# Placing rows stream by stream and looping VectorE's first and fourth attention

### What does this kernel compute?

```python
x = x + _L0_xattn_ref(ctx_1024, _layernorm(x, axis=-1), W0, W1, mask)
x = x + _L0_ffn_ref(_layernorm(x, axis=-1), router_w, w1, b1, w2, b2)
...
x = x + _L3_xattn_ref(_layernorm(x, axis=-1), ctx_1024, ctx_1024, mask, Wq_w, Wq_b, Wk_w, Wk_b)
x = x + _L3_ffn_ref(_layernorm(x, axis=-1), gate_w, w1, b1, w2, b2)

def _L0_xattn_ref(context, mem0, W0, W1, mask):      # u = mem0
    for W in (W0, W1):
        key_ = einsum('bpd,md->bpm', u, W)
        w = softmax(where(m, neg_inf, einsum('bpm,blm->bpl', key_, context)))
        u = u + einsum('bpl,bld->bpd', w, context)
...
def _L3_xattn_ref(query, key, value, mask, ...):
    q = query @ Wq_w.T + Wq_b; k = key @ Wk_w.T + Wk_b
    return softmax(where(mask == 0, -1e9, q @ k.T * scale)) @ value
```

### Which lines change?

In both attentions TensorE counts each stream's four tiles by themselves (`count_group`), and VectorE makes a stream's positions (`placed`) after the next stream's choice of experts, with a running end per expert that it adds up; GpSimd waits for one stream at a time. The positions of attention 0's first turn are now made in that turn. VectorE's two turns become a loop in attention 0 and in attention 3. In attention 3 each round adds the experts' outputs to its own rows at its beginning; in attention 0 the statistics of the second turn's rows are computed in both rounds. ScalarE takes the roots for the normalization as the first step of a turn, ahead of the turned context (attention 0) or the keys (attention 3). Left out of the diff are declarations of tiles and semaphores, and most of the removed lines, which stand in the kernel above.

```diff
...
+        def count_group(pe, out_, chosen):
+
+            def columns(hot, first, last):
+                return hot[:, first:last, :].rearrange("p t e -> p (t e)")
+            for k, hot in enumerate(chosen):
+                pe.matmul(out_[:, 0:G * E], tri[:, :], columns(hot, 0, G), start=(k == 0), stop=True, skip_group_check=True)
+                for d in range(1, G):
+                    pe.matmul(out_[:, d * E:G * E], ones[:, :], columns(hot, 0, G - d), start=False, stop=True, skip_group_check=True)
+                for j in range(G):
+                    ins = pe.matmul(out_[:, G * E:(G + 1) * E], ones[:, :], columns(hot, j, j + 1), start=False, stop=True, skip_group_check=True)
+            return ins
+
+        def spread_first(pool, SS, i, w):
+            pool.wait_ge(SS[w].act.sem, SS[w].ACT.at(i, "tail_kept"))
+            pool.wait_ge(first_positions.sem, i * W + w + 1)
+            spread_choice(pool, i, w, 0)
+
+        def spread_choice(pool, i, w, k):
+            for t in range(w * G, (w + 1) * G):
+                pool.indirect_dma_start(xfirst, bass.IndirectOffsetOnAxis(ap=first_spots[:, i, k, t:t + 1], axis=0), ROWS[:, i * N + t, :], None).then_inc(first_rows_spread[w].sem, 16)
+
+        def spread_second(pool, i, w):
+            pool.wait_ge(first_rows_spread[w].sem, (2 * i + 1) * 16 * G)
+            at = slice(i * N + w * G, i * N + (w + 1) * G)
             pool.tensor_copy(ROWS.bitcast(U32)[:, at, P], odd_number[:, at]).then_inc(second_choices.sem, 1)
-            pool.wait_ge(second_choices.sem, 2 * i + half + 1)
+            pool.wait_ge(second_choices.sem, i * W + w + 1)
+            spread_choice(pool, i, w, 1)
 
         def attention_0():
...
                     pool.tensor_copy(bsp[:, 2, :], bres[:, 1, :]).then_inc(bias_split_made.sem, 1)
                     with pool.Fori(0, TURNS - 1) as i:
                         weave(body(w, i, SS[w], T[w], True) for w in range(W))
-                    kept_and_placed(pool, SS, 0)
-                    spread_first(pool, 0, 0, 0)
+                    spread_first(pool, SS, 0, 0)
+                    spread_first(pool, SS, 0, 1)
                     weave(body(w, TURNS - 1, SS[w], T[w], False) for w in range(W))
-                    spread_first(pool, 0, 0, 1)
-                    for half in range(2):
-                        second_choice(pool, 0, half)
-                        spread_first(pool, 0, 1, half)
-                    kept_and_placed(pool, SS, 1)
-                    for half in range(2):
-                        spread_first(pool, 1, 0, half)
-                    for half in range(2):
-                        second_choice(pool, 1, half)
-                        spread_first(pool, 1, 1, half)
+                    for w in range(W):
+                        spread_second(pool, 0, w)
+                        if w + 2 < W:
+                            spread_first(pool, SS, 0, w + 2)
+                    for w in range(2):
+                        spread_first(pool, SS, 1, w)
+                    for w in range(W):
+                        spread_second(pool, 1, w)
+                        if w + 2 < W:
+                            spread_first(pool, SS, 1, w + 2)
 
                 @block.tensor
                 def _(pe):
...
-                        if w == 0:
-                            pe.wait_ge(first_places_read.sem, i + 1)
+                        pe.wait_ge(first_places_read.sem, i * W + (w + 1))
                         for h, b_ in ((0, B_), (1, A_)):
                             ins = pe.matmul(b_[:, :], wsmall[:, h, :], flat(group(CTT, g)), start=True, stop=True)
                         ins.then_inc(S.pe.sem, S.PE.tick("keys"))
...
-                        for half, lhs in enumerate((tri, ones)):
-                            for k in range(2):
-                                ins = pe.matmul(T[0]["B"][:, half * N * E:(half + 1) * N * E], lhs[:, :], hot[:, k, :, :].rearrange("p t e -> p (t e)"), start=(k == 0), stop=(k == 1))
-                        ins.then_inc(first_places.sem, 1)
-                    pe.wait_ge(first_places_read.sem, TURNS + 1)
+                            count_group(pe, T[w]["B"], [hot[:, k, w * G:(w + 1) * G, :] for k in range(2)]).then_inc(first_places.sem, 1)
+                    pe.wait_ge(first_places_read.sem, (TURNS + 1) * W)
                     pe.wait_ge(weights_b.sem, weights_b.value)
                     pe.wait_ge(loaded.sem, loaded.value)
                     for i in range(TURNED):
...
                         g, A_, B_ = i * W + w, t["A"], t["B"]
+                        if w == 0:
+                            roots_by_log(act, i, 0, st)
                         act.wait_ge(S.pe.sem, S.PE.at(i, "turn_ctx"))
                         act.copy(flat(group(CTT, g)), A_[:, :]).then_inc(S.act.sem, S.ACT.tick("ctx_turned"))
                         yield
...
                         act.copy(t["keys"][:, 0, :], B_[:, :])
                         act.copy(t["keys"][:, 1, :], A_[:, :]).then_inc(S.act.sem, S.ACT.tick("keys_kept"))
                         yield
-                        if w == 0:
-                            roots_by_log(act, i, 0, st)
                         for h in range(2):
                             act.wait_ge(S.pe.sem, S.PE.at(i, f"turn_u{h}"))
                             act.copy(flat(t["uT"][:, :, :]), B_[:, :]).then_inc(S.act.sem, S.ACT.tick(f"u_turned{h}"))
...
                     def here(i, w):
                         dve.wait_ge(x_loaded[w].sem, i * 16 + 16)
 
...
-                    dve.sem_inc(first_places_read.sem, 1)
+                    def placed(i, w):
+                        own, B_ = slice(w * G, (w + 1) * G), T[w]["B"]
+                        dve.wait_ge(first_places.sem, i * W + (w + 1))
+                        ch.link(dve.tensor_tensor(place[:, own, :], B_[:, 0:G * E].rearrange("p (j e) -> p j e", e=E), ends0[:, :].unsqueeze(1).to_broadcast([P, G, E]), ALU.add))
+                        dve.tensor_tensor(ends0[:, :], ends0[:, :], B_[:, G * E:(G + 1) * E], ALU.add).then_inc(first_places_read.sem, 1)
+                        ch.link(dve.tensor_tensor(picked[:, :, own, :], hot[:, :, own, :], place[:, own, :].unsqueeze(1).to_broadcast([P, 2, G, E]), ALU.mult))
+                        ch.link(dve.tensor_reduce(spot_f[:, :, own], picked[:, :, own, :], AX.X, ALU.add))
+                        dve.tensor_copy(first_spots[:, bass.ds(i, 1), :, own].rearrange("p i k t -> p (i k) t"), spot_f[:, :, own]).then_inc(first_positions.sem, 1)
+                    dve.sem_inc(first_places_read.sem, W)
+                    dve.tensor_scalar(odd_number[:, :], row_number[:, :], 2.0, 1.0, ALU.mult, ALU.add)
+                    ch.link(dve.tensor_scalar(region[:, :], iota8[:, :], float(REGION), None, ALU.mult))
+                    dve.tensor_copy(ends0[:, :], region[:, :])
                     for _ in next_rows(dve, ch, 0, st, here, (W,)):
                         pass
-                    for i in range(TURNS):
+                    with dve.Fori(0, TURNS) as i:
                         head_norms(dve, ch, i, SS, st, T)
...
-                        weave([body(w, i, SS[w], T[w]) for w in range(W)] + [next_rows(dve, ch, i + 1, st, here, (1, 1, 0, 1, 1))])
+                        weave([body(w, i, SS[w], T[w]) for w in range(W)] + [next_rows(dve, ch, TURNS - 1, st, here, (1, 1, 0, 1, 1))])
                         tail_norms(dve, ch, i, SS, st_tail, T)
-                        weave(tail_dve(dve, ch, i * W + w, i, SS[w], T[w]["tl"], T[w]["A"], [hot[:, 0, :, :], hot[:, 1, :, :]]) for w in range(W))
-                        counted(i)
-                    places(TURNS - 1)
+                        for w in range(W):
+                            weave([tail_dve(dve, ch, i * W + w, i, SS[w], T[w]["tl"], T[w]["A"], [hot[:, 0, :, :], hot[:, 1, :, :]])])
+                            if w:
+                                placed(i, w - 1)
+                        placed(i, W - 1)
+                        ch.link()
+                    dve.tensor_copy(first_pad_at, ends0[0:1, :]).then_inc(first_ends.sem, 1)
                     dve.tensor_tensor(leads[:, 0, :], MX[:, :, 1], MX[:, :, 0], ALU.subtract).then_inc(first_leads.sem, 1)
-                    tile_tables(dve, ch, TILES_TOP2, ends0[:, TURNS - 1, :], region[:, :], marks, scratch)
+                    tile_tables(dve, ch, TILES_TOP2, ends0[:, :], region[:, :], marks, scratch)
                     ch.link()
                     dve.wait_ge(first_leads_exp.sem, 1)
                     ch.link(dve.tensor_scalar(leads[:, 0, :], leads[:, 1, :], 1.0, None, ALU.add))
...
                     for i in range(TURNS):
                         for w in range(W):
                             pool.wait_ge(SS[w].act.sem, SS[w].ACT.at(i, "tail_kept"))
-                        pool.wait_ge(positions_made.sem, NG + i + 1)
-                        for t in range(N):
```

(73 more changed lines are left out.)

### Where does the old version spend its time?

The page is one execution under the profiler, slowest core; times in us unless marked ns, Lnnn a source line. Parts: engine busy times, 40 slices in busy tenths (PEclk is TensorE's granted clock), DMA queues, the critical chain, the costliest instruction groups (busy, mean ns, idle before and its releaser), DMA issues. The chain is left out here.

```text
span 1812.5 us, 36757 instructions
## 1 busy us (share of the span) xinstructions
PE 1441.8 (80%) x10382; PEld 1305.9 (72%) x10383; DVE 1156.6 (64%) x3674; ACT 826.0 (46%) x2538; POOL 763.9 (42%) x753
## 2 busy tenths in 40 slices
PE   6684199966667579999999999999996697545394
PEld 4564199954446569999999999999995697324394
DVE  4646044458876457777787787878776565676243
ACT  4353055521123246666666666666663232323252
POOL 2146444410001644555656574747363565011442
PEclk8787599986576889999999999999998799767697
DMA  9301122250011120000000000000000222500223
GB/s 230 14 19 53 57 64 64 61 170 1 1 47 52 54 93 1 13 1 16 10 14 10 12 12 3 21 0 12 0 13 13 78 84 69 186 11 13 72 64 118
DMA packets 94150, 82.75 MB, mean 46 GB/s; under 512 B 17076, under 2 KB 81047, under 8 KB 93927
## 3 DMA queue, kind: packets, MB, share of 16 engines
q1 hardware_dynamic: 74952, 52.24, 11.0%
q0 software_dynamic: 11936, 24.55, 4.1%
q10 hardware_dynamic: 7168, 4.86, 1.0%
HBM read 51.93 MB, written 31.25 MB: 46 GB/s over the span
## 5 line engine op out<-in xcount | busy, mean ns | idle before, releaser
L1961 POOL TENSOR_TENSOR paired_rows<-paired_rows,rinv 128x1024 f32<-128x1024 f32 x128 | 242.6, 1895 | 283.2 <-DVE rinv L2249 279.8
L2128 ACT ACTIVATE paired_rows<-psum_banks,neg_max 128x256 f32<-128x256 f32 x512 | 237.6, 490 | 0.2
L2240 DVE TENSOR_TENSOR probs_turned_lo<-psum_banks,probs_turned_hi 128x512 fp32r<-128x512 f32 x256 | 175.6, 686 | 95.9 <-ACT probs_turned_hi L2110 86.8
L2008 PE MATMUL psum_banks<-y_turned_parts,queries_hi 128*128 128x256 f32 x1024 | 200.4, 293 | 3.0 <-DVEq L1862 3.0
L2043 PE MATMUL psum_banks<-probs_turned_hi,y_rows 128*128 128x512 f32 x512 | 191.9, 415 | 0.5 <-issue 0.5
L2110 ACT CAST probs_turned_hi<-psum_banks 128x512 fp32r<-128x512 f32 x256 | 151.1, 590 | 55.5 <-PE psum_banks L1992 53.1
L1992 PE MATMUL psum_banks<-ident,paired_rows 128*128 128x128 f32 x1024 | 154.9, 274 | 7.7 <-DVEq L1862 4.4
L2008 PEld LDWEIGHTS psum_banks<-y_turned_parts,queries_hi 128*128 128x128 f32 x1024 | 158.4, 191 | 3.5 <-issue 3.5
L2254 DVE TENSOR_REDUCE neg_max<-psum_banks 128x4 f32<-128x1024 f32 x128 | 156.1, 1220 | 7.3 <-PE psum_banks L2008 3.5
L2110 ACT CAST queries_hi<-psum_banks 128x512 fp32r<-128x512 f32 x128 | 75.1, 586 | 172.7 <-PE psum_banks L2031 168.3
L2008 PE MATMUL psum_banks<-y_turned_parts,queries_lo 128*128 128x256 f32 x512 | 144.9, 283 | 0.0
(11 more groups left out here) (696 smaller groups left out, 3350.8 us busy)
## 6 DMA issues: line engine op xcount, KB each, us to landing
paired_rows<-expert_rows SPq DMA_DIRECT2D x16, 512.0 KB, 6.0
tile_rows<-rows_by_expert SPq DMA_DIRECT2D x110, 64.5 KB
tile_rows<-rows_by_expert_first SPq DMA_DIRECT2D x71, 64.5 KB
expert_w_b<-in_L_ffn_w_dram SPq DMA_DIRECT2D x2, 2048.0 KB, 13.1
tile_rows<-expert_rows SPq DMA_DIRECT2D x8, 512.0 KB, 3.6
x_rows<-in_x_dram SPq DMA_DIRECT2D x8, 256.0 KB, 5.4
normed_rows_dram<-paired_rows SPq DMA_DIRECT2D x1, 2048.0 KB, 9.8
expert_w_a<-in_L_ffn_gate_up_w_dram SPq DMA_DIRECT2D x1, 2048.0 KB, 9.7
```

The source lines that it names most:

```text
L1961: ins = pool.tensor_tensor(probs[:, p, :, :], probs[:, p, :, :], rinv[:, p, :].unsqueeze(2).to_broadcast([P, 4, 256]), ALU.mult)
L2008: ins = pe.matmul(bank[S_BANKS[par] + h // 2][:, (h % 2) * 256:(h % 2 + 1) * 256], queries[q][:, h, :], yparts[:, 2 * s2 + y, :], start=(k ...
L2128: ins = act.activation(probs[:, par, h, :], bank[S_BANKS[par] + h // 2][:, (h % 2) * 256:(h % 2 + 1) * 256], ACT.Exp, bias=nmax[:, par, h: ...
L2240: ins = dve.tensor_tensor(lo, bank[bank_][:, :], hi.bitcast(F32), ALU.subtract)
```

### How fast was the old version?

| what | value |
| --- | --- |
| median of 3 runs | 1822.6 us |
| the profiled execution's own time / its span | 1814.22 / 1812.5 us |
| TensorE busy | 1441.8 us (80%) |
| VectorE busy | 1156.6 us (64%) |
| ScalarE busy | 826.0 us (46%) |
| GpSimd busy | 763.9 us (42%) |
| instructions | 36757 |
| mean granted TensorE clock | 0.873 |
| stores of attention 0's rows (64), first to last start | 112.8 to 208.0 us |
| stores of attention 3's rows (32), first to last start | 1621.3 to 1694.6 us |

### What was expected?

Attention 0 and attention 3 were each taken to end with GpSimd's last row store, before the experts' first tiles load. Loop costs of 12 us against 6 gained gave 1829 us, range 1814 to 1843.

### Did it help?

Run time went up by 0.97%.

The changed kernel takes 1839.1 us (median of 10 executions, 1833.0 to 1843.2) where the kernel before took 1821.7 us beside it (10 executions, 1815.6 to 1826.3): ratio 1.0097, 95% interval 1.0078 to 1.0116, so it is slower by 17.4 us. The profiled execution took 1839.55 us, its span is 1837.8 us, 25.3 us above that of before, whose profiled execution (1814.22 us) was one of its shortest.

What follows compares the result with a forecast made beforehand.

Steps and rivals of the forecast that it cites:

- the change acts in two stages: Attention 0 and attention 3: each ends when GpSimd's last row store is out; experts' first tiles load only after that.
- The adding in front of attention 3's second turn: Attention 3: first turn about 10.4 us shorter, some 14.7 us unhidden in front of the second: net 4.3 us lost.
- The register work of the loops (12 us): Looped VectorE adds, 1.47 us a group against 1.18 unrolled: 6 us attention 3's turns, 4 attention 0, 2 first adding.
- Attention 3 as a whole: Attention 3: about 3 us gained alone, against loop costs of 6 us for its two turns and 2 for first adding.
- Roots before keys: Attention 3: taking the roots before the keys gives back most of the 3.69 us wait.
- the terms for these two: Attention 3: roots return most of 3.69 us; placing ends turns 2 us later, GpSimd's last-turn rows come 6 us earlier.
- wrong in sign for the roots: Attention 0: roots before the turned context start the second turn about 2 us later; about 3 us gained before loop costs.
- The strongest other way: Both attentions: register work hides behind waits for TensorE, earlier stores count in full, 1813 us; faster by over 0.5%: 0.13.

### Why the prediction came out as it did

The change made the kernel 17.4 us slower (1839.1 against 1821.7 us); the prediction was 1829 us, 7 slower, within 1814 to 1843. The direction was right and the range held the time, but that is luck: the reason was not in the prediction, and the loss is more than twice the one forecast.

**The main cause was no step of the prediction.** It said that the change acts in two stages, attention 0 and attention 3, and summed over those; everything else it put at nothing. That step failed. Measured, attention 2 pays most: it took 777.6 us instead of 755.9, 21.7 us more, with unchanged code. Looping VectorE's attention 0 took 191 instructions out ahead of attention 2's loop, and at its new place every jump back costs 3.5 us instead of 0.3, with five packets of instructions, 8 KB each, fetched in each round where there had been none. TensorE then pauses 3.45 us and runs at half its clock for about 3 us more: 5 us a round, four times. With the changed kernel's code brought back to its old place by drains the kernel took 1816.0 us and attention 2 756.7; with 65 drains put into the kernel before, and nothing else, it took 1843.9 us and attention 2 777.6; the kernel before took 1816.8 us beside these. That is shown. These two bad places lie 256 instructions apart; no others were tried, so what decides it stays open.

**The adding in front of attention 3's second turn: mechanism and size right.** The forecast was a first turn 10.4 us shorter against 14.7 us in front of the second. Measured, with attention 2's code at its old place, against the same kernel with VectorE's attention 3 unrolled: 10.7 shorter, 15.8 of adding, net 5.1 where 4.3 was forecast. Left out was the loop's own jump, 3.4 us.

**The register work of the loops (12 us) was the right kind of cost, mis-sized, and without the jump.** It stands for registers computed behind each drain of a loop. The forecast took 0.29 us more for each group of four adds in a loop, partly hidden: 6 us for attention 3's two turns, 2 for its first adding, 4 for attention 0. In attention 3 VectorE's pauses of "issue", about 0.2 us each, sum to 5.3 us without the jump, against 0.6 unrolled, so under 5 where 8 were forecast; the jump, 3.4 us, was in no term. In attention 0, 4 us were forecast; placing and loop together cost 3 there, about as much as its one jump. So the sum comes near 12 by other terms.

**Attention 3 as a whole came near its forecast.** Roots before keys gave back the wait, 3.69 us to 0.56. With VectorE's attention 3 unrolled, so that roots and placing act alone, it takes 143.4 us against 151.4 before: 8.0 less, where the terms for these two add up to about 7. With the loop, and attention 2's code at its old place, it takes 155.6, 4.2 more than before; by the prediction's terms it was 5. In the changed kernel it is 7.4 more. The unchanged attention 3 alone took 151.4 to 154.0 us in three profiles, so that differences of 2 or 3 us say little here. Unrolled there, and with attention 2's code in place, the whole kernel takes 1797.8 us, 19 less than before.

**Attention 0 was wrong in sign for the roots.** The prediction said that ScalarE, which must now take the roots before the turned context, would start the second turn 2 us later, and that attention 0 gains 3 us less 4 for its loop. Measured, it ends 12.1 us earlier. Moving the roots alone, in the kernel before, ends it 15.2 us earlier and takes the kernel to 1806.4 us: VectorE had waited 10.98 us in the first turn and 11.76 in the second for roots that ScalarE took only after its other steps; with the roots first it waits 0.57 in each. The forecast looked at what stands behind the roots on ScalarE, and not at who waits for them.

**So two errors nearly met.** Attention 0 gained 12.1 us where 1 lost was forecast, 13 us of error; attention 2 lost 21.7 where nothing was. Not settled is attention 1, with unchanged code: from layer 1's first adding to attention 2's first statistics the profiles show 235.3 to 243.8 us over six kernels, 7 us more in the changed kernel than before. TensorE's matmuls are busy there for 152.2 us before and 159.1 in the changed kernel, VectorE for 168.3 and 168.7; TensorE's mean granted clock is 0.70 and 0.68. Why it was granted less is not shown: there is one profile of each, and executions of the kernel before alone differ by up to 12 us.

The strongest other way, 1813 us because the register work hides, comes near the 1816.0 us of the changed kernel with its code at the old place, but by another sum: attention 0's gain, largely spent in attention 3 and attention 1.

### What carries over to other kernels?

A change of an engine's instruction count moves all of that engine's code behind it, and a loop far away can start to fetch its instructions again at each jump: after such a change compare the "issue" time in front of every loop's first operation and the instruction queue's packets per round, and shift the code by drains in a place where the engine is idle to tell it from the change's own effect. A jump that idles VectorE for 3 us can be paid a second time where TensorE waits on it: behind seven of eight such pauses here the granted clock fell from 1.00 to 0.50. Before putting work ahead of a wait, look up in the waits who waits for it: here one moved step of ScalarE was worth 10 us of the kernel by the medians.

### What did the runs show of the hardware that was not expected?

- A loop of 316 VectorE instructions jumps back in 0.3 us at one place of the instruction stream and in 3.5 us at places 65 instructions further back or 191 further forward. In the slow case five packets of 8 KB come in per round, in the fast case none.
- The one jump of each new two-round loop took VectorE 2.8 to 3.1 us to its next record (3.2 to 3.6 us of "issue"), in attention 0 and in attention 3, also in the kernel where attention 2's loop was fast.
- After a pause of 3.45 us of TensorE the granted clock stayed near 1.00 (0.96) through the first 1.45 us of work and then was 0.50 (1.2 of 2.4 GHz) for the next 3 us; in the kernel with 65 drains it was 0.50 from the first work behind the first jump on and back at 1.00 from 952 us, and behind the fourth jump it did not fall.
- A drain costs next to nothing when the engine is idle: with 191 more of them the experts' first tile came at 198.8 us, without them at 199.1. The records of the 65 stand 0.04 us apart.
